# Two mixtures of experts: routing as a three-chunk pipeline, normalisation on ScalarE

## What was changed

DVE still takes the statistics, now with the mean's sign turned, and makes a shift of -mean x rstd for each token; ACT writes the normalised tile as x * rstd + shift. The statistics of a chunk are cut in two halves, `moments` (up to the variance) and `scales` (from the root on). DVE takes `scales` of chunk n+1 before `choose` of chunk n, and `moments` of chunk n+2 between `choose` and `position` of chunk n. PE turns a chunk and the features of the chunk after it, then takes the prefix sums of the chunk before, then the logits. In layer 0 the four later chunks share one batch of statistics. The pieces of weights begin at chunk 1 instead of chunk 0: `pieces(n)` is empty for chunk 0 and (0,1), (2,3), (4,5), (6,7) for chunks 1 to 4; ACT splits them ahead of its copies of the chunk, DVE ahead of `choose`.

```diff
-    STATISTICS = [(0, 1), (1, 3), (3, CHUNKS)] if affine else [(n, n + 1) for n in range(CHUNKS)]
+    STATISTICS = [(0, 1), (1, CHUNKS)] if affine else [(n, n + 1) for n in range(CHUNKS)]
+    batch_of_chunk = [next(i for i, (_, ending) in enumerate(STATISTICS) if n < ending) for n in range(CHUNKS)]
...
+        def pieces(n):
+
+            return range(max(0, 2 * n - 2), min(PIECES, 2 * n))
...
-            for n in range(CHUNKS + 1):
-                if n < CHUNKS:
-                    for g in groups(n) if f is not None else ():
+            def features(n):
+                if f is not None and n < CHUNKS:
+                    for g in groups(n):
                         turn_features(g)
-                    for first in groups(n)[0::2]:
-                        for g in (first, first + 1):
-                            transposes(g)
-                        for g in (first, first + 1):
-                            logits(g)
-                if n == 0:
-                    prefix(0)
-                elif n > 1:
+
+            features(0)
+            for n in range(CHUNKS):
+                for g in groups(n):
+                    transposes(g)
+                features(n + 1)
+                if n:
                     prefix(n - 1)
+                for g in groups(n):
+                    logits(g)
+            prefix(CHUNKS - 1)
...
-            for n in range(CHUNKS + 1):
+            def normalise(g):
+                for t in range(g * GT, (g + 1) * GT):
+                    last = act.activation(made[:, t, 0:P], c.x[:, t * P:(t + 1) * P], ACT.Identity, bias=shift_of[:, t:t + 1], scale=c.rstd[:, t:t + 1])
+                last.then_inc(s["xn_ready"], 1)
+
+            def take_turned(g):
+                act.wait_ge(s["transposed"], g + 1)
+                if g >= 2:
+                    act.wait_ge(s["routed"], g - 1)
...
+            deviations(0)
+            for n in range(CHUNKS):
+                act.wait_ge(s["normal"], batch_of_chunk[n] + 1)
+                for g in groups(n):
+                    normalise(g)
+                for piece_no in pieces(n):
+                    split_hi(piece_no)
+                for g in groups(n):
+                    take_turned(g)
                 for i, (begins, _) in enumerate(STATISTICS):
-                    if begins == n:
+                    if begins == n + 1:
                         deviations(i)
...
+            def scales(i):
+
+                cols = of_batch(i)
+                dve.wait_ge(s["deviation"], spreads[0])
                 step(dve.reciprocal(c.rstd[:, cols], sd[:, cols]))
...
+                dve.tensor_tensor(shift_of[:, cols], c.mean[:, cols], c.rstd[:, cols], ALU.mult).then_inc(s["normal"], 1)
...
-            begin_chunk(0)
+            moments(0)
+            scales(0)
+            batch_at(1, moments)
             dve.wait_ge(s["constants"], 1)
             for n in range(CHUNKS):
-                if 0 < n < CHUNKS - 1:
-                    begin_chunk(n + 1)
+                batch_at(n + 1, scales)
+                for piece_no in pieces(n):
+                    split_lo(piece_no)
                 choose(n)
+                batch_at(n + 2, moments)
                 position(n)
-                if n == 0:
-                    begin_chunk(1)
                 for part, (tiles, _, _) in enumerate(PARTS):
                     if tiles == STARTS[n + 1]:
                         list_slots(part)
-                if 2 * n < PIECES:
-                    split_lo(2 * n)
-                    split_lo(2 * n + 1)
```

More of the change, by code:

```diff
@@ L1163, in stage_mixture @@
         gap, ex, den = (sb(n, [P, TILES]) for n in ("gap", "ex", "den"))
+        shift_of = sb("shift_of", [P, TILES])
         mean2, half, sq, m2, var, sd, v2 = (sb(n, [P, TILES]) for n in ("mean2", "half", "sq", "m2", "var", "sd", "v2"))
@@ L1206, in stage_mixture @@
         H_BANK, SCORE_BANK, COUNT_BANK, F_BANK = 0, 2, 4, 6
-        s = semaphores(nc, ctx, L, "numbered constants bias_zero bias_copied deviation spread xn_ready transposed hT_ready routed step gap_ready exp_done weighed row_sums offsets placed "
+        s = semaphores(nc, ctx, L, "numbered constants normal bias_zero bias_copied deviation spread xn_ready transposed hT_ready routed step gap_ready exp_done weighed row_sums offsets placed "
                        "listed split_hi split_lo biases_out turned x_hi_ready x_lo_ready up u_ready uhi_ready ulo_ready down y_ready y_turned goal_ready to_ready back_ready raw_in0 raw_in1 table_out0 table_out1 table_out2 table_out3 "
@@ L1502, in split_hi @@
                 act.copy(piece(n, 0), raw(n)).then_inc(s["split_hi"], 1)
-            for n in range(CHUNKS + 1):
+            def normalise(g):
[6 more added lines that the diff above has]
+                    act.wait_ge(s["routed"], g - 1)
+                if affine:
+                    m = act.activation(h[g % 2][:, :], ps[:, H_BANK + g % 2, :], ACT.Identity, bias=gb[:, 1:2], scale=gb[:, 0:1])
+                else:
+                    m = act.copy(h[g % 2][:, :], ps[:, H_BANK + g % 2, :])
+                m.then_inc(s["hT_ready"], 1)
+            deviations(0)
[7 more added lines that the diff above has]
+                    take_turned(g)
                 for i, (begins, _) in enumerate(STATISTICS):
-                    if begins == n:
+                    if begins == n + 1:
                         deviations(i)
[L1508 to L1517, removed]
-                if 2 * n < PIECES:
-                    split_hi(2 * n)
-                    split_hi(2 * n + 1)
             act.wait_ge(s["gap_ready"], CHUNKS)
@@ L1599, in _, with of_batch, root, moments @@
             spreads = [0]
-            def statistics(i):
-                begins, ending = STATISTICS[i]
-                cols = slice(STARTS[begins], STARTS[ending])
+            def of_batch(i):
+                return slice(STARTS[STATISTICS[i][0]], STARTS[STATISTICS[i][1]])
+            def root(instruction):
+                instruction.then_inc(s["spread"], 1)
+                spreads[0] += 1
+            def moments(i):
+                cols = of_batch(i)
                 if not affine:
-                    for g in range(STARTS[begins] // GT, STARTS[ending] // GT):
+                    for g in range(cols.start // GT, cols.stop // GT):
                         xg = c.x[:, g * GN:(g + 1) * GN]
@@ L1609, in statistics @@
                         dve.tensor_tensor(xg, ps[:, F_BANK + g % 2, :], xg, ALU.add).then_inc(s["f_added"], 1)
-                    dve.wait_ge(s["f_added"], STARTS[ending] // GT)
-                    for t in range(STARTS[begins], STARTS[ending]):
+                    dve.wait_ge(s["f_added"], cols.stop // GT)
+                    for t in range(cols.start, cols.stop):
                         last = tile_stats(dve, c, t)
@@ L1614, in statistics @@
                 me, mo, qe, qo = (c.halves[:, cols, j] for j in (1, 4, 2, 5))
[L1616 to L1619, removed]
                 dve.tensor_tensor(mean2[:, cols], me, mo, ALU.add)
@@ L1623, in statistics @@
                 step(dve.tensor_tensor(m2[:, cols], qe, qo, ALU.add))
-                dve.tensor_scalar(c.mean[:, cols], mean2[:, cols], 0.5, None, ALU.mult)
+                dve.tensor_scalar(c.mean[:, cols], mean2[:, cols], -0.5, None, ALU.mult)
                 step(dve.scalar_tensor_tensor(sq[:, cols], half[:, cols], 0.25, half[:, cols], ALU.mult, ALU.mult))
@@ L1725, in split_lo, with batch_at @@
                 dve.tensor_tensor(piece(n, 1), raw(n), piece(n, 0).bitcast(F32), ALU.subtract).then_inc(s["split_lo"], 1)
-            def begin_chunk(n):
+            def batch_at(n, part):
                 for i, (begins, _) in enumerate(STATISTICS):
                     if begins == n:
-                        statistics(i)
-                for g in groups(n):
-                    normalise(g)
-            begin_chunk(0)
+                        part(i)
+            moments(0)
+            scales(0)
+            batch_at(1, moments)
             dve.wait_ge(s["constants"], 1)
             for n in range(CHUNKS):
-                if 0 < n < CHUNKS - 1:
-                    begin_chunk(n + 1)
+                batch_at(n + 1, scales)
+                for piece_no in pieces(n):
+                    split_lo(piece_no)
                 choose(n)
+                batch_at(n + 2, moments)
                 position(n)
-                if n == 0:
-                    begin_chunk(1)
                 for part, (tiles, _, _) in enumerate(PARTS):
```

## The computation

```python
x = x + _L0_gnn_ref(_layernorm(x), adj, ...)          # attention
x = x + _L0_ffn_ref(_layernorm(x), ...)               # mixture, layer 0
x = x + _L1_gnn_ref(_layernorm(x), adj, ...)          # graph convolution and LSTM
x = x + _L1_ffn_ref(_layernorm(x), ...)               # mixture, layer 1

def _layernorm(x, axis=-1, eps=1e-05):
    m = jnp.mean(x, axis=axis, keepdims=True)
    v = jnp.var(x, axis=axis, keepdims=True)
    return (x - m) / jnp.sqrt(v + eps)

# a mixture (layer 0 also normalises a second time and applies gamma and beta)
logits = jnp.einsum('bsd,de->bse', xn, Wr) + br
top_vals, top_idx = jax.lax.top_k(logits, 2)
w = jax.nn.softmax(top_vals, axis=-1)
for e in range(8):
    h = act(jnp.einsum('bsd,dh->bsh', xn, W1[e]) + b1[e])     # gelu in layer 0, relu in layer 1
    y = y + (jnp.einsum('bsh,hd->bsd', h, W2[e]) + b2[e]) * w_full[..., e, None]
```

## Baseline

| what | value |
|---|---|
| median of three runs | 1760.35 us (1757.41 to 1760.84) |
| the profiled execution: time, span | 1757.47 us, 1755.4 us |
| busy: PE, DVE, ACT, POOL | 1281.2, 1104.1, 908.4, 837.6 us |
| mean granted TensorE clock | 0.868 |
| stage of layer 0: first POOL instruction, first send, last slot's sums begin | 270.08, 287.79, 672.37 us |
| stage of layer 1: first POOL instruction, first send, end of the span | 1291.18, 1311.21, 1755.4 us |

### One profiled run, no edit

The page is one execution under the profiler, slowest core; times in us unless marked ns, Lnnn a source line. Parts: engine busy times, 40 slices in busy tenths (PEclk is TensorE's granted clock), DMA queues, the critical chain, the costliest instruction groups (busy, mean ns, idle before and its releaser), DMA issues. The chain is left out here.

```text
span 1755.4 us, 24554 instructions
## 1 busy us (share of the span) xinstructions
PE 1281.2 (73%) x7400; PEld 1129.7 (64%) x7400; DVE 1104.1 (63%) x2807; ACT 908.4 (52%) x1551; POOL 837.6 (48%) x846
## 2 busy tenths in 40 slices
PE   2699995436746630389989669998955549999967
PEld 2699994335535520368878668888954438878847
DVE  6688875645536636743322497788766767767754
ACT  2699882126636634322222476665731127767746
POOL 0498874677777775000000260122015677777761
PEclk9799995559979975799999899999975569999988
DMA  5799302345646626011010499700005368778837
GB/s 196 179 274 263 83 1 70 115 138 168 182 134 191 194 88 203 31 36 36 24 48 24 117 275 272 182 1 1 1 30 179 115 221 254 244 236 258 258 115 279
DMA packets 244179, 250.96 MB, mean 143 GB/s; under 512 B 18784, under 2 KB 214112, under 8 KB 238432
## 3 DMA queue, kind: packets, MB, share of 16 engines
q1 hardware_dynamic: 224608, 207.59, 42.8%
q0 software_dynamic: 19456, 41.98, 6.7%
HBM read 125.18 MB, written 124.34 MB: 142 GB/s over the span
## 5 line engine op out<-in xcount | busy, mean ns | idle before, releaser
L1345 POOL DMA_INDIRECT rows_out<-gc_f,L1ex_to x156 | 156.5, 1003 | 52.0 <-issue 47.4
L1345 POOL DMA_INDIRECT rows_out<-L0ex_back,L0ex_to x156 | 155.9, 999 | 47.6 <-issue 46.7
L950 POOL CAST ls_w_hi<-ls_raw 128x256 fp32r<-128x256 f32 (+1 forms) x10 | 5.8, 582 | 345.0 <-DMA ls_raw<-in_WhhT 282.8
L402 POOL TENSOR_TENSOR att_e<-att_e,att_q 128x1024 f32<-128x1024 f32 x64 | 150.6, 2377 | 31.4 <-ACT att_e L460 31.4
L1338 POOL DMA_INDIRECT rows_in<-L1ex_made,L1ex_pos x128 | 127.1, 993 | 76.4 <-DVE L1ex_pos L1690 38.3
L1338 POOL DMA_INDIRECT rows_in<-L0ex_made,L0ex_pos x128 | 128.1, 1001 | 61.2 <-issue 38.1
L1542 ACT ACTIVATE gc_f<-L1ex_ps,gc_y_hi 128x512 f32<-128x512 f32 x156 | 107.5, 689 | 65.4 <-PE L1ex_ps L1435 58.6
L1435 PE MATMUL L1ex_ps<-gc_y_hi 128*128 128x512 f32 x312 | 131.9, 424 | 5.6 <-DMA gc_y_hi<-split_weights 4.8
L1760 DVE TENSOR_TENSOR gc_y_lo<-gc_f,gc_y_lo 128x512 fp32r<-128x512 f32 x156 | 108.5, 695 | 41.3 <-ACT gc_y_lo L1544 34.9
L1444 PE MATMUL L1ex_ps<-gc_y_lo,gc_y_hi 128*128 128x512 f32 x468 | 134.4, 397 | 0.0
L1060 PE MATMUL ls_ps<-gc_y_hi,ls_w_hi 128*128 128x344 f32 (+2 forms) x334 | 112.3, 336 | 27.8 <-ACT ls_go L990 18.6
(11 more groups left out here) (354 smaller groups left out, 3828.3 us busy)
## 6 DMA issues: line engine op xcount, KB each, us to landing
rows_in<-unused_row SPq DMA_DIRECT2D x16, 4224.0 KB, 36.7
gc_y_hi<-split_weights SPq DMA_DIRECT2D x39, 1028.0 KB, 7.3
L0ex_wt<-split_weights SPq DMA_DIRECT2D x39, 516.0 KB
L0ex_rows<-rows_in SPq DMA_DIRECT2D x39, 264.0 KB, 2.9
L1ex_rows<-rows_in SPq DMA_DIRECT2D x39, 264.0 KB, 3.5
L0ex_made<-rows_out SPq DMA_DIRECT2D x16, 512.0 KB, 7.9
gc_adj<-in_adjT SPq DMA_DIRECT2D x16, 512.0 KB, 3.6
split_weights<-gc_y_hi SPq DMA_DIRECT2D x16, 512.0 KB, 5.0
```

What stands on the lines that cost most here:

```text
L402: pool.tensor_tensor(e[i % NE][:, :], e[i % NE][:, :], q[i % NQ][:, :], ALU.add).then_inc(s["e_ready"], 1)
L950: pool.tensor_copy(w_hi[w][:, cols], raw[w][:, cols]).then_inc(s["next_hi"], 1)
L1345: pool.indirect_dma_start(d.made[:, :], bass.IndirectOffsetOnAxis(to[j % NY][:, k:k + 1], 0), back[:, j % NY, k * P:(k + 1) * P], None).th ...
```

## Expected

The prediction took GpSimd's queue of indirect DMAs, full to the end of both mixtures, as the bound: 1760.35 - 8 (layer 0) + 6 (layer 1), about 1758 us, 8 times in 10 between 1748 and 1766.

## Measured

Change in run time: -0.33%.

The change made the kernel a little faster: median 1753.13 us of ten runs against 1758.15 us of ten runs of the kernel before beside them, ratio 0.9967 with a 95% interval of 0.9956 to 0.9979, so 5.0 us at the medians.

A forecast was written before the change was run, and what follows sets the result against it.

The forecast's parts named there:

- The measure: Both mixtures: the routing is worth only what it does to the moment from which GpSimd runs without a gap.
- 8 us for layer 0: Layer 0: chunks 1 and 2 placed before GpSimd needs them, a slightly costlier first chunk; 8 us less.
- 8.7 less 0.8 for the later first send: Layer 0: about 8.7 us of GpSimd's waits go; extra root, shift and batch in the first chunk cost some 0.8 us.
- the first send 12 us later: Layer 1: chunk 2's moments between choosing and positioning chunk 0 move the first send 12 us later.
- 29 us from chunk to chunk: Layer 1: with ACT waiting for loads, chunks 1 and 2 are each placed about 29 us after the one before.
- the rival by which the loads would take 4 us longer under the denser sends: Layer 1: loads 4 us longer in each of two chunks, losing 14 us, 1766 us in all; no separate chance given.
- the term of 6 us: Layer 1: chunk 2's sends begin near 1381.5 instead of 1375.56; 6 us more.
- the branch (faster by over 0.2%): Whole kernel: faster by over 0.2%, chance 0.40, beside 0.35 within 0.2% and 0.25 slower by over 0.2%.

## Looking back

### Why the prediction was right on the side and short on the size

**The measure.** The forecast said that each mixture is worth what the change does to the moment from which GpSimd's queue of indirect DMAs runs without a gap. That held. In layer 1 the stretch from the end of GpSimd's last wait for row numbers to the end of the kernel was 379.84 us before and 379.90 us after, and between 379.7 and 380.7 us in four variants, while that moment itself moved between 73.8 and 86.6 us. It was 381.5 us with DVE normalising, and 387.3 us with later weights in the old kernel, where GpSimd had to wait again for the first result. So the measure holds as long as nothing behind that moment makes GpSimd wait.

**The main cause.** The 5.0 us are what layer 0 gains, less what layer 1 loses: layer 0's two waits of 3.89 and 5.46 us in GpSimd's queue are gone, the first send comes 1.25 us later, and layer 0 reaches its sums 7.9 us earlier (395.96 instead of 403.82 us). With the change in layer 0 alone and the old routing in layer 1 the kernel took 1750.42 us beside 1761.63 of before, ratio 0.9944, where the whole change has 0.9967; the intervals of the two ratios just overlap (up to 0.9961, from 0.9956). The forecast had 8 us for layer 0, which is 8.7 less 0.8 for the later first send.

**What in the change closed the gaps.** In the kernel before DVE waited 10.06 us for PE's prefix sums of chunk 1, which stood behind all transposes and logits of the chunk after. With only the prefix sums moved ahead in the old kernel, layer 0 had one wait of 1.25 us left, its first sum came after 395.5 us, and the kernel took 1746.24 us. So that part alone is enough for layer 0's gain, and its ratio, 0.9922 (0.9905 to 0.9940), is better than that of the whole change, since layer 1 gains 4.7 us by it instead of losing 2.2. Whether the other parts would do it without that one was tried for one of them: later weights alone left 1.97 and 5.45 us.

**Layer 1, the step that was mis-sized.** The forecast had the first send 12 us later; it was 11.8 (31.80 instead of 20.03 us), as the moments of chunk 2 stand ahead of `position` of chunk 0. With them behind `position`, and PE's prefix sums ahead of the features, it came 7.9 us earlier, the last wait ended 7.5 us earlier and the kernel took 1744.67 us, ratio 0.9920. The forecast then had 29 us from chunk to chunk, since ACT waits for weights that are asked for only one turn earlier, and so 6 us of loss. The mechanism was right: from the low split to the arrival of the second piece went 13.6 us in one chunk and 13.1 in the next (13.2 before), so the rival by which the loads would take 4 us longer under the denser sends did not occur, and with pieces 2 to 7 of layer 1 not loaded the last wait ended 12.8 us earlier and the kernel took 1737.58 us, ratio 0.9875. But the chunks were 27.2 and 27.6 us apart, not 29, so chunk 2 was sent only 2.2 us later than before. Those 1.8 and 1.4 us, with 0.2 us at the first send and some rounding, are the 3.8 us by which the term of 6 us was too large. What was too long in the 29 us is the work behind the loads: 29 less 13.2 leaves 15.8 us for ACT, PE and DVE, and in a turn of 27.7 us they took 14.1 (27.7 - 13.6). A part of that may be PE: its 16 turns of features took 3.41 us at a mean granted clock of 0.58 (1333.27 to 1336.68), where 16 of them had taken 3.85 us at 0.50 in the kernel before (1321.34 to 1325.19). The forecast gives no terms for the 29 us, so the rest stays open.

**The sum.** 8 less and 6 more gave 2 us less, 1758 us from 1760.35. Measured were 7.9 less and 2.2 more in the traces, and 5.0 us at the medians, from a median before that was itself 2.2 us lower this time (1758.15). The ratio is 0.33% below 1, in the branch (faster by over 0.2%) to which the forecast gave 0.40.

**The parts that looked harmless.** Splitting the weights a chunk later is no gain of its own: alone in the old kernel it cost 0.27% (1763.62 us beside 1758.88). The table was complete so late there that the first slot's matmuls started 154.0 instead of 141.5 us into the stage, GpSimd waited 2.49 us for the first result, and its last send came 7.5 us later. In the new order, with the chunks closer together, they started at 137.3 us (1422.20 - 1284.89), and GpSimd had no such wait. Normalising on ACT is slower by the tile (16 tiles in 6.27 us, 4.19 on DVE), and still worth 7.3 us in layer 1: with DVE normalising in the new order the kernel took 1761.93 us, ratio 1.0018, since DVE stands ahead of the low split that asks for the loads. In layer 0 it was worth nothing (395.96 and 396.0 us).

The Trainium skill, "ScalarE: Activation LUTs", Rules for kernel authors, gives multiplications and additions to VectorE, and about 0.3 us plus 0.83 ns an element for an ACTIVATE with a pointer as its bias. An estimate by that page is 0.41 us for 128 elements, near this trace's pitch of 6.27 / 16 = 0.39 us; a single one of these instructions lasts 0.48 us in the trace, as they overlap. By the tile the trace agrees with the choice of VectorE (0.26 against 0.39 us). For the whole kernel the measurement differs here, by the 7.3 us above: the chain counts, not the time of the operation.

Not separated: what each part of the new order on PE does without the others (but for the prefix sums), and whether a third buffer for the loads would take the wait away in a kernel that computes everything. Neither was tried.

### What to carry to other kernels

Where a queue runs full to the end, mark the moment from which it never waits again; a change ahead of it is worth the move of that moment, unless it makes the queue wait anew behind it, as the later weights did. In a software pipeline, look at what each in-order engine does between the input of the last consumer and its own wait: one small operation behind a big block (the prefix sums) or one block ahead of it (the moments, the low split) moves every turn. Moving a transfer's user later hides nothing if the request moves with it.

### What the runs showed of the hardware

An indirect DMA took GpSimd 0.96 us in the median, in both layers, before and after, and the next one then started 1.26 us after it; 16 sends are 20 us at this pace. It is not a constant: of the 284 of a layer some lasted 1.1 to 1.5 us and single ones 2.2 and 2.47 us in the kernel before, and in the old kernel with later weights the longer ones in layer 1 added some 5 us. Its end in the timeline is not the arrival of the data: in the kernel before, the last send of layer 1 stands with 1.07 us at 1533.66, and the chain gives it 3.30 us to landing.

```profile
1533.66 3.30 DMA rows_in<-L1ex_made,L1ex_pos
```

This agrees with the Trainium skill, "Perfetto Trace Analysis", DMA Instruction — SWDGE (GPSIMD), by which such an instruction ends in the profile when the last descriptor is written, not when the data has moved; the writing of descriptors itself no run here shows.

In the new routing PE's granted clock changed within one turn. Stretches of layer 1, after (us, busy time of PE, PEld, DVE, ACT, POOL, granted clock, DMA share, GB/s):

```profile
1317.00:1331.00 14.00, 2.23 (x8) 1.43 (x8) 4.82 (x18) 7.72 (x18) 10.84 (x11) 0.50 0.84 274
1331.00:1344.00 13.00, 9.91 (x60) 9.37 (x60) 8.73 (x38) 2.29 (x6) 4.93 (x6) 0.63 0.10 33
...
1333.50:1336.30 2.80, 2.80 (x14) 2.33 (x14) 1.41 (x3) 0.00 (x0) 1.97 (x3) 0.53 0.15 48
1336.30:1340.00 3.70, 3.70 (x34) 3.70 (x33) 3.67 (x15) 1.17 (x2) 0.91 (x1) 0.94 0.11 37
1340.00:1344.00 4.00, 1.45 (x7) 1.35 (x7) 3.66 (x23) 0.24 (x2) 0.14 (x1) 0.50 0.01 4
```

In the first, PE worked 2.23 of 14 us at 0.50, which is the level of 1.2 GHz. From 1331.54 on it worked without a pause: the clock stood at 0.50 until 1333.50, at 0.53 in the mean from there to 1336.30, and at 0.94 in the 3.7 us after that, so most of those ran at the other level, 2.4 GHz. In the last 4 us, with 1.45 us of work, it was back at 0.50. So it was the logits that ran fast, and the turns of features before them hardly. In the kernel before, PE worked 13.22 of 15 us in the stretch from 1331 to 1346, at 0.50 throughout. What decides between the levels is not shown here. The first stretch moved 274 GB/s on DMA; it is the one in which the pieces of weights took 13.6 us from split to arrival.
